# Bias products inside the tiles of a routed FFN, tile results copied and stored by ScalarE, and an earlier router

### What is the reference?

```python
e = leaky_relu(feat_1 + feat_2.T, 0.2)
U = softmax(where(adj > 0, e, -9e15), axis=1)
prop_u = 0.5 * U @ x
rowsum = sum(U * 0.5 * U, axis=1)
xi = x * rowsum[:, None]
feat = soft_threshold(coe[2]*(prop_u - xi) + (1-coe[2])*(x + prop_u - xi), 1e-6)
pu = U @ feat
feat_odd2 = feat - coe[3] * pu
feat_even2 = pu + feat_odd2 * rowsum[:, None]
feat_odd2 = coe[0] * feat_odd2 + (1.0 - coe[0]) * h0
out = coe[1] * feat_even2 + (1.0 - coe[1]) * feat_odd2
...
logits = xn @ Wr + br
top_vals, top_idx = top_k(logits, 2)
w = softmax(top_vals)
for e in range(8):
    h = gelu(xn @ W1[e] + b1[e])
    y = y + (h @ W2[e] + b2[e]) * w_full[..., e, None]
```

### What was edited?

- The product of `b2` with the routing weights, made per superblock and added to `x2`, is made for the last two superblocks alone. For the routed ones `b2` enters each tile as three more matmuls into the accumulator of the result: a one-hot row of the tile's expert against `b2` split in three bf16 parts.
- A tile's result is copied from PSUM to SBUF by ScalarE, which also issues its store, one round later; both were VectorE's and SyncE's.
- The row factors of the graph layer are folded into the scale of the accumulators once (`row_factors`), so that the layer takes one addition of rows instead of two scaled ones, and the parts that don't need the accumulators are done first, in pairs 0 and 1.
- Normalisation, router and slots stand two pairs sooner; the tables of a phase are made in pairs 14 and 15 instead of pairs 0 and 1 of the next superblock.
- The 18 stores of 512 KB that clear the scatter area stood between the loads of the first pass, and stand behind them.

```diff
+        owned = [b[0:E, 112:124].bitcast(BF16) for b in tab]
...
+        here = t1[:, 3, F + 24:F + 25]
+        b2p = [t1[0:E, 0, F:F + 64].bitcast(BF16), t1[0:E, 0, F + 64:2 * F].bitcast(BF16), t1[0:E, 1, F:F + 64].bitcast(BF16)]
+        b2rest = scr[0:E, 8 * NT:8 * NT + F]
...
@@ -360,9 +365,6 @@
                     store_features(s - 2)
                 if c == 4 and s:
                     rows(s - 1)
-                if m % 3 == 2 and m // 3 < ZEROS:
-                    clear(m // 3)
-
...
+            for n in range(ZEROS):
+                clear(n)
...
-            def store_tile(k, i):
-                n = k * NT + i
-                sp.wait_ge(ty_ready, n + 1)
-                sp.dma_start(y_dram[k][i * P:(i + 1) * P, :], ytile[n % RT]).then_inc(y_out[n % RT], 16)
-
...
                 for i in range(NT):
                     load_tile(k, i)
-                    if i >= RT:
-                        store_tile(k, i - RT)
-                for i in range(NT - RT, NT):
-                    store_tile(k, i)
...
+                if s == 0:
+                    act.wait_ge(factors2_ready, 1)
...
+                    if 0 <= r - 3:
+                        store_tile(k, r - 3)
                     if 0 <= r - 1 < NT:
                         gelu_tile(k, r - 1)
+                    if 0 <= r - 2:
+                        result_tile(k, r - 2)
+                    if r == NT + 1:
+                        store_tile(k, NT - 1)
+
+            def result_tile(k, i):
+
+                n = k * NT + i
+                act.wait_ge(ty_done, n + 1)
+                if n >= RT:
+                    act.wait_ge(y_out[n % RT], n // RT * 16)
+                nc.scalar.activation(ytile[n % RT], bank[7][:, 0:F], ACT.Copy).then_inc(ty_ready, 1)
+
+            def store_tile(k, i):
+                n = k * NT + i
+                act.wait_ge(ty_ready, n + 1)
+                act.dma_start(y_dram[k][i * P:(i + 1) * P, :], ytile[n % RT]).then_inc(y_out[n % RT], 16)
...
-                    if p == 7:
+                    if p == 5:
                         root(s - 1)
-                    if p == 13:
+                    if p == 11:
                         gap(s - 1)
...
+                nc.vector.tensor_copy(b2p[0], b2s[:])
+                dve.drain()
+                nc.vector.tensor_tensor(b2rest, b2s[:], b2p[0], ALU.subtract)
+                dve.drain()
+                nc.vector.tensor_copy(b2p[1], b2rest)
+                dve.drain()
+                nc.vector.tensor_tensor(b2rest, b2rest, b2p[1], ALU.subtract)
+                dve.drain()
+                nc.vector.tensor_copy(b2p[2], b2rest)
...
+            def row_factors():
+
+                nc.vector.tensor_scalar(own[:], rs[:], coe[:, 1:2], coe[:, 10:11], ALU.mult, ALU.add)
+                dve.drain()
+                nc.vector.tensor_scalar(rs[:], own[:], coe[:, 8:9], coe[:, 1:2], ALU.mult, ALU.add)
+                dve.drain()
+                nc.vector.tensor_tensor(cc[:], cc[:], rs[:].unsqueeze(2).to_broadcast([P, T, 3]), ALU.mult)
+                dve.drain().then_inc(factors2_ready, 1)
+
+            def layer_origin(s):
+                dve.wait_ge(x2_in, s * 48 + 48)
+                nc.vector.scalar_tensor_tensor(xs[:], h0s, coe[:, 11:12], xs[:], ALU.mult, ALU.add)
+                dve.drain()
+
+            def layer_features(s):
+                for t in range(SB):
+                    nc.vector.scalar_tensor_tensor(x2[s][:, t, :], ft[:, t, :], own[:, s * SB + t:s * SB + t + 1],
+                                                   xs[:, t, :], ALU.mult, ALU.add)
+                dve.drain().then_inc(x_used, 1)
...
+                for t in range(SB):
+                    nc.vector.scalar_tensor_tensor(t1[:, t, 0:F], colmean[:], cc[:, s * SB + t, 2:3],
                                                    t1[:, t, 0:F], ALU.mult, ALU.add)
                 dve.drain()
-                dve.wait_ge(x2_in, s * 48 + 48)
...
-            def layer_rows(s):
-                pu = t1[:, :, 0:F]
-                nc.vector.scalar_tensor_tensor(ft, pu, coe[:, 8:9], ft, ALU.mult, ALU.add)
-                nc.vector.scalar_tensor_tensor(xs[:], pu, coe[:, 1:2], xs[:], ALU.mult, ALU.add)
-                dve.drain()
...
-                dve.drain().then_inc(x_used, 1)
+
+            def add_rows(s):
+                nc.vector.tensor_tensor(x2[s], x2[s], t1[:, :, 0:F], ALU.add)
+                dve.drain()
...
                 if s < ROUTED:
                     nc.vector.tensor_copy(gate[:, s], loc[:, 14:16])
-                dve.drain()
-                nc.vector.tensor_tensor(wf[s][:, 0], wf[s][:, 0], wf[s][:, 1], ALU.add).then_inc(wf_ready, 1)
+                else:
+                    for k in range(2):
+                        nc.vector.tensor_tensor(wf[s][:, k], hot[s][:, k],
+                                                loc[:, 14 + k].unsqueeze(2).to_broadcast([P, SB, E]), ALU.mult)
+                    dve.drain()
+                    nc.vector.tensor_tensor(wf[s][:, 0], wf[s][:, 0], wf[s][:, 1], ALU.add).then_inc(wf_ready, 1)
...
+                nc.vector.tensor_scalar(owned[k][:, 0:NT], expert[0:E], here[0:E], None, ALU.is_equal)
...
-                        result_tile(k, r - 2)
...
+                if p == 14:
+                    row_factors()
...
-                    if p == 0 and f and f % 2 == 0:
-                        tile_counts()
...
+                    if p == 12 and f == 0:
                         route_constants()
-                    if p == 1 and f and f % 2 == 0:
-                        tile_tables(f // 2 - 1)
+                    if p == 0:
+                        layer_origin(f)
...
+                        layer_features(f)
                     if p == 2:
...
-                        if f:
+                        if f >= ROUTED + 1:
                             expert_biases(f - 1)
...
-                        layer_rows(f)
-                        if f:
+                        add_rows(f)
+                        if f >= ROUTED + 1:
                             add_biases(f - 1)
                     if p == 5:
...
-                        if f and f % 2 == 0:
-                            tile_biases(f // 2 - 1)
+                        norm_stats(f)
                     if p == 6:
...
-                    if p == 7:
-                        norm_stats(f)
-                    if p == 8:
                         norm_rows(f)
...
+                    if p == 0 and f and f % 2 == 0:
+                        tile_biases(f // 2 - 1)
...
-                    if p == 10:
+                    if p == 8:
...
-                    if p == 11:
+                    if p == 9:
...
+                    if p == 10:
+                        two_largest(f)
+                    if p == 11 and f < ROUTED:
+                        earlier_tokens(f)
...
-                        two_largest(f)
+                        expert_weights(f)
...
-                        earlier_tokens(f)
-                    if p == 14:
-                        expert_weights(f)
-                    if p == 15 and f < ROUTED:
                         token_slots(f)
...
-                    if s in (5, 7) and p in (9, 10, 13, 14):
-                        add_routed((s - 5) // 2, (9, 10, 13, 14).index(p) // 2, (9, 10, 13, 14).index(p) % 2)
+                    if p == 14 and f % 2 and f < ROUTED:
+                        tile_counts()
+                    if p == 15 and f % 2 and f < ROUTED:
+                        tile_tables(f // 2)
+                    if s in (5, 7) and p in (11, 12, 14, 15):
+                        add_routed((s - 5) // 2, (11, 12, 14, 15).index(p) // 2, (11, 12, 14, 15).index(p) % 2)
...
-                if s:
-                    pe.wait_ge(b2_added, s)
+                if 0 < s <= ROUTED:
+                    pe.wait_ge(slots_ready, s)
...
+                if i == 0:
+                    pe.wait_ge(tables_ready, k + 1)
                 if n:
                     pe.wait_ge(ty_ready, n)
                 for c in range(HH):
                     mm = nc.tensor.matmul(bank[7][:, 0:F], htile[n % 2][:, c, :], w2t[n % RT][:, c, :],
-                                          start=(c == 0), stop=(c == HH - 1))
+                                          start=(c == 0), stop=False)
+                for c in range(3):
+                    mm = nc.tensor.matmul(bank[7][:, 0:F], owned[k][:, i:i + 1].to_broadcast([E, P]), b2p[c],
+                                          start=False, stop=(c == 2))
                 mm.then_inc(ty_done, 1)
...
-                    if p == 0 and f:
-                        weights_to_columns(f - 1)
-                    if p == 2 and f:
-                        expert_biases(f - 1)
+                    if p == 6:
+                        rows_to_columns(f)
                     if p == 8:
-                        rows_to_columns(f)
-                    if p == 10:
                         logits(f)
```

(101 more changed lines are left out.)

### What did one profiled run look like?

One profiled execution on the slowest core, in us unless ns is written; L12 is line 12 of the kernel. 1 busy time (PEld: TensorE's weight loads), 2 busy tenths in 40 slices (PEclk: granted clock), 3 DMA queues, 4 the chain that ended last, 5 costly groups with the idle time before them and its releaser, 6 DMA issues. The chain is left out here.

```text
span 872.9 us, 31680 instructions
## 1 busy us (share of the span) xinstructions
PE 735.6 (84%) x12336; PEld 707.0 (81%) x12336; DVE 684.6 (78%) x2163; ACT 628.8 (72%) x1051; POOL 215.6 (25%) x359
## 2 busy tenths in 40 slices
PE   1657899999699999995898996999779996686898
PEld 1657898999699999995798895999769996585576
DVE  6579999798589999997899987777858877563655
ACT  3669999899599999985677784777556774553443
POOL 3088112020001120202011522040661407500700
PEclk9669999999799999998999998999989998999899
DMA  7256688787768887714021504444173623754101
GB/s 242 76 178 208 191 280 263 235 278 235 245 189 258 272 285 248 220 40 145 2 87 38 157 19 125 122 139 141 52 201 106 176 63 94 215 133 132 46 19 37
DMA packets 105362, 135.14 MB, mean 155 GB/s; under 512 B 7896, under 2 KB 62208, under 8 KB 105216
## 3 DMA queue, kind: packets, MB, share of 16 engines
q1 hardware_dynamic: 99536, 118.92, 44.7%
q0 software_dynamic: 5680, 14.19, 5.4%
HBM read 109.67 MB, written 23.41 MB: 152 GB/s over the span
## 5 line engine op out<-in xcount | busy, mean ns | idle before, releaser
L1422 PE MATMUL bank<-v,ring 128*128 128x128 f16 x8192 | 550.3, 220 | 51.1 <-DVE ring L883 23.9
L1422 PEld LDWEIGHTS bank<-v,ring 128*128 128x128 bf16 x8192 | 499.1, 98 | 61.6 <-issue 44.7
L628 ACT ACTIVATE ring<-edges,kpow 128x512 bf16<-128x512 int8 x512 | 352.5, 717 | 145.6 <-PE bank L1422 105.4
L1428 PE MATMUL bank<-sq,ring 128*128 128x6 bf16 x2048 | 285.8, 168 | 3.1 <-issue 3.1
L883 DVE TENSOR_SCALAR ring<-edges,kpow 128x512 bf16<-128x512 int8 x512 | 234.3, 488 | 52.9 <-PE bank L1428 29.9
L1428 PEld LDWEIGHTS bank<-sq,ring 128*128 128x128 bf16 x2048 | 197.6, 96 | 0.0
L864 DVE TENSOR_SCALAR z<-thr,f 128x512 uint8<-128x512 f32 x256 | 113.7, 486 | 1.0
L556 POOL DMA_INDIRECT z_dram<-edges,wts x48 | 55.6, 1158 | 149.1 <-DVE wts L1154 93.0
L707 ACT ACTIVATE edges<-bank,edges,bound 128x128 f32<-128x128 f32 x138 | 55.1, 449 | 26.5 <-PE bank L1535 26.0
L491 POOL TENSOR_TENSOR loc<-loc,wts 128x16 f32<-128x16 f32 x8 | 1.8, 226 | 245.6 <-DVE loc L891 245.6
L873 DVE SCALAR_TENSOR_TENSOR edges<-bank,z 128x256 uint32<-128x256 uint32 x128 | 53.9, 421 | 10.2 <-PE bank L1442 0.6
(11 more groups left out here) (261 smaller groups left out, 851.1 us busy)
## 6 DMA issues: line engine op xcount, KB each, us to landing
stage<-in_adj SPq DMA_DIRECT2D x43, 1024.0 KB, 6.2
nat<-in_adj SPq DMA_DIRECT2D x21, 1024.0 KB, 6.0
edges<-w_dram SPq DMA_DIRECT2D x69, 256.0 KB
z_dram<-scr SPq DMA_DIRECT2D x18, 512.0 KB, 7.1
edges<-z_dram SPq DMA_DIRECT2D x69, 64.0 KB
y_dram<-edges SPq DMA_DIRECT2D x69, 64.0 KB, 2.8
edges<-in_x SPq DMA_DIRECT2D x4, 512.0 KB, 7.4
thr<-thr_dram SPq DMA_DIRECT2D x8, 256.0 KB, 6.8
```

The source lines that it names most:

```text
L628: nc.scalar.activation(by_tile(ring[:, 0, (2 * p + q) % 4, :]), by_pair(codes8[:, ds((jt + q) * N + s * W, W)]), ACT.Relu, scale=kpow[:, 0 ...
L1422: mm = nc.tensor.matmul(acc[t][:, g * F:(g + 1) * F], lhs, v[:, g, jt + q, k * F:(k + 1) * F], start=lead and g + k == 0 and t % 2 == 0, s ...
L1428: mm = nc.tensor.matmul(squares[:, o:o + 6], lhs, sq[:, jt + q, g, :], start=lead and g == 0 and t == 0, stop=False, skip_group_check=True)
```

### What were the times without the change?

| | us |
|---|---|
| median of 3 runs | 880.19 (876.3 to 885.83) |
| the profiled execution's own time | 874.58 |
| its span | 872.9 |
| TensorE matmuls busy | 735.6 (84%) |
| VectorE busy | 684.6 (78%) |
| ScalarE busy | 628.8 (72%) |
| GpSimd busy | 215.6 (25%) |
| TensorE busy in the stretch 750 to 800 | 35.1 of 50 |

### What happened to the run time?

The edit saved 3.0% of the run time.

The changed kernel takes 853.17 us (median of 4 runs, 847.93 to 855.04) against 878.25 us before (median of 4, 873.52 to 885.83). The ratio is 0.9697, with a 95% interval of 0.9613 to 0.9781.

What follows compares the result with a forecast made beforehand. TensorE was taken to set the second pass's pace, idling mostly for weight tiles from SyncE's queue. Terms -25 - 6 + 3 + 10 + 4 - 1 = -15 us gave 865 from 880 us, 8 times in 10 between 850 and 886.

Steps and rivals of the forecast that it cites:

- Weight tiles: TensorE's second-pass waits for weight tiles, from SyncE's queue with its 0.60 us stores: about 25 of 38 us back.
- Clearing stores: Taking the clears out of the first pass gives 1 us; in flight later, they cost the first superblock 4 us.
- The first superblock's inputs: Second pass: inputs wanted at once while 9.4 MB of moved clears are in flight, 4 us lost.
- VectorE's relief: Second pass: VectorE sheds 69 copies, routed tokens' bias work, half the row blend; 6 of 15.7 us mask wait back.
- Bias products: TensorE: removed bias products and transposes roughly pay for three narrow matmuls in each of 69 tiles; 3 us lost at most.
- ScalarE's new work: Copy 0.37 and issue 0.60 us per tile; ScalarE becomes the last phase's limit at 2.5 us per tile; 10 us charged.

### Why was the forecast right, and which of its terms were not?

The kernel went from 878.25 to 853.17 us, 25 us less; 865 us was forecast, with a range of 850 to 886 us. The direction was right, and so were two of the three parts that carry the gain. The third, the clearing stores, had been given 1 us of gain and 4 us of loss and brought about 8 us of gain. That the sum came as near as 12 us is in part luck: this miss and a loss of 10 us on ScalarE that did not come were partly made up by gains that did not come and costs that were too low.

**The main cause.** Three parts of the change carry the gain, in shares of like size, and each was measured by undoing it in the changed kernel. With the stores of tile results back in SyncE's queue the kernel took 862.3 us (9.1 more), with the router and the tables of a phase two pairs later 863.3 us (10.2 more), and with the 18 clearing stores back in the first pass 861.3 us (8.2 more). The executions of these three lie between 860.0 and 866.7 us and those of the changed kernel between 847.9 and 855.0, so each share is clear of the spread, but their order is not. With all three undone it took 880.1 us, 1.006 of the kernel before (1.003 to 1.009), so the rest of the change, taken together, makes it no faster.

**Weight tiles (forecast: 25 of 38 us back, from a shorter queue and an earlier start of each phase).** The mechanism was right. TensorE's wait for them fell from 38.2 to 9.3 us. In the third phase SyncE's loads came 3.07 us apart with the 0.60 us store between them, and the superblock with that phase went from 85.0 to 76.4 us. Put back, the store restored the 3.07 us and took that superblock to 84.5 us; added alone to the kernel before, ScalarE's stores took it to 77.9 us and the whole to 868.4 us. The earlier router acts where a phase starts: with it undone the first weight tile made TensorE wait about 4 us, and superblocks 3 and 5 grew from 50.1 and 49.1 to 55.2 and 54.5 us. But the fall of a wait is not the gain. The three superblocks in which a phase starts lost 22.2 us, and with all three parts undone the wait was 23.4 us in a kernel as slow as the one before.

**The clock, left out of the sum.** The granted clock was 0.94, 0.91 and 0.92 in the three superblocks where a phase starts, and 1.00, 1.00 and 0.98 after the change; it went back to 0.94 in superblocks 3 and 5 with the late router. What it costs stands in superblock 5 of the kernel before:

```profile
625.98 1.95 PE L1422 MATMUL bank<-v,ring 128*128 128x128 f16 x32 [0.21 <-DVE ring L883]
633.55 0.39 PE L1525 MATMUL bank<-t,edges 128*128 128x128 f16 x2 [5.62 <-DMA edges<-w_dram]
633.73 3.62 PE L1422 MATMUL bank<-v,ring 128*128 128x128 f16 x32
```

After the wait of 5.6 us for the first weight tile, 32 matmuls took 3.62 us where the same 32 took 1.95 us ahead of it. The granted clock was 0.50 from 632 to 636 us, which is 1.2 GHz, the lower of the two levels, and 1.00 again from 638 us on. The Trainium skill tells of the same in "TensorE: Matmul & The Clock Gate", section "HAM oscillation — how this bites in real kernels": a wait for a DMA puts the clock back, and the next work starts at half rate. The trace agrees: in these 32 matmuls the wait of 5.6 us cost TensorE 1.7 us more than itself.

**Clearing stores (forecast: 1 us from the first pass, and 4 us lost because they delay the first superblock's inputs).** Wrong in both. The time between GpSimd's first and last set of row sums in the first pass, seven superblocks, is 275.6 to 276.4 us in four kernels that clear later and 282.0 to 287.1 us in four that clear there. The clears added short stops of TensorE that the profile puts down to issue: beside one long stop of 6.5 to 7.3 us that every kernel has, they add up to 7.2 us before and to 0.5 us after. In their new place the clears cost nothing that shows: from the last row sums to superblock 1 the kernel takes 59.2 us with them and 59.1 us with the clears back in the first pass.

Why the short stops come with the clears is open. Full DMA engines do not explain it alone: in the kernel before, TensorE was busy for 1.55 of the 3 us from 157 to 160 at a DMA share of 0.96, but in the changed kernel it was busy for 10.00 of the 10 us from 405 to 415 at a share of 1.04. Late instructions would be one cause. The Trainium skill, "Runtime: NRT & Kernel Launch", section "Instruction fetch mechanics", says that an engine's sequencer fetches its instructions through a DMA queue of its own. The page of the profile shows such queues with 2.0 MB in all, and no run here separates them.

**The first superblock's inputs (forecast: 4 us lost to the clears).** The loss was 6.1 us (superblock 1 from 34.3 to 40.5 us), its cause another. VectorE waits 4.5 us for the stored features, and does so just the same with the clears in the first pass (4.5 us, 41.0 us). In the trace they are wanted in pair 0 instead of pair 3, at 442.7 us, and their load, issued at 443.0 us, takes 4.1 us to land. TensorE's wait for masks in this superblock rose from 1.7 to 6.1 us. The rest, 1.7 us, goes with the earlier router: with that undone the superblock takes 38.8 us. No run moves the step back to pair 3, so this cause is read and not tested.

**VectorE's relief (forecast: 6 of 15.7 us).** Nothing came back. VectorE is busy for 654.3 instead of 684.6 us, but TensorE's wait for its masks, counted from the end of the first pass, rose from 16.2 to 24.8 us. What counts is where the work stands: 4.4 us of the rise are the late inputs of superblock 1, and 5.5 us stand in superblocks 3, 5 and 7, where VectorE now makes the tiles' gelu biases in pair 0, ahead of masks that TensorE waits for.

**Bias products (forecast: 3 us net at most).** Too small. Without the three narrow matmuls in each tile the kernel took 833.5 us, a ratio of 0.9513 against 0.9697, and the five superblocks with tiles took 19.5 us less. They had been priced against the bias products and transposes that were removed, but the superblock without tiles shows those at 2.4 us, some 14 us for six if all are alike (an estimate). A product of 8 rows is no cheaper than one of 128: a median of 215 against 219 ns for the matmul, 93 against 98 ns for its weight load. The Trainium skill, "TensorE: Matmul & The Clock Gate", section "LDWEIGHTS (loading the stationary operand)", puts a load's time down to its columns and not to its rows; the trace agrees. Where the tiles fill TensorE, superblocks 4 and 6, the change made the kernel slower by 1.7 and 2.9 us, and there 47.3 of 47.6 and 47.7 us are busy.

**ScalarE's new work (forecast: 10 us, as the next limit at 2.5 us per tile).** The traces show nothing lost; no run moves the copy alone. The issue of a store holds ScalarE's queue for 0.33 us instead of the 0.60 us taken from SyncE, and the mask runs beside it: both start at 757.5 us. The copy takes 0.27 us instead of 0.37. ScalarE still waits 0.6 us for TensorE in each round, and TensorE's waits for the gelu fell from 5.8 to 3.1 us. The limit of the third phase is again partly SyncE, whose loads now come some 2.45 us apart, and partly TensorE at 2.22 us a round.

By stretches of the two traces the account closes without an estimate: start +1.5, first pass -9.5, from there to superblock 1 +2.8, superblock 1 +6.1, superblock 2 -2.4, the three superblocks with the start of a phase -22.2, the two full of tiles +4.5, end -0.4, together -19.6 us, which is the difference of the two spans (872.9 and 853.3 us). The medians differ by 25.1 us. In the terms of the forecast, the gain by the clears was some 8 us too small, ScalarE 10 us too dear and the gain by weight tiles 4 us too small; against these, VectorE's 6 us did not come, the bias products cost about 3 us more (20 less 14, where 3 had been allowed) and the first inputs 2 us more. That makes -26 us of -15. The terms overlap, and a wait is not a gain, so this is a check of size and no exact account.

### What carries over to other kernels?

In an in-order queue that issues the loads of a pipeline, count every entry between two loads; a store that has to be issued can go to an engine whose queue can issue it beside its own work, and the trace of one round tells whether it does. A transfer that nobody waits for can still cost: 9.4 MB of stores cost 6 to 11 us between the loads of one pass and nothing that shows behind them, so try it in both places. The fall of a wait is not the gain: compare stretches of the same work, and let the windows of both kernels start at the same instruction. A small matmul inside an inner step is paid in full when TensorE is busy there, however few rows it has: multiply it by the number of steps before setting it against a larger one outside.

### What was not expected of the hardware?

- A DMA issue on ScalarE's queue took 0.33 us and overlapped an activation of 0.72 us that started 0.01 us before it; on SyncE the same store took 0.60 us.
- Spreading 9.4 MB of stores over the first pass cost 6 to 11 us there without any engine waiting for one of them; TensorE's stops carry no releaser in the profile, 14.2 us of them with the stores and 7.2 us without, of which 7.0 and 6.7 us are one stop that every kernel has.
- Three bf16 matmuls with 8 rows added 0.36 us to a tile between two starts of dense work (0.86 against 0.50 us).
